# Output projections as three products of 16-bit halves, VectorE making the low half, turns unrolled

### Which function is being tuned?

```python
def attn(xin):                      # block 0, stage A
    ...
    p = jax.nn.softmax(scores, axis=-1)
    o = jnp.einsum('bhqk,bhkd->bhqd', p, v)
    o = jnp.transpose(o, (0, 2, 1, 3)).reshape(Bs, Lx, Cx)
    return o @ Wproj.T + bproj
x = x + attn(_ln(x) * (scale1 + 1.0) + shift1) * gamma1
h = _gelu_tanh((_ln(x) * (scale2 + 1.0) + shift2) @ Wfc1.T + bfc1)   # stage M
x = x + (h @ Wfc2.T + bfc2) * gamma2
...
y = jnp.einsum('bhts,bhsd->bhtd', attn, v_exp)                       # block 1, stage C
out = y.transpose(0, 2, 1, 3).reshape(B, T, C) @ Wo.T
return x + out
```

### What was edited?

The weights of both projections are split once into 16-bit high and low halves (VectorE, in turns 0 and 4, scaled by WS = 64). ScalarE's copy of the transposed output becomes a 16-bit one, the high half; a new VectorE step, `outputs_low`, subtracts it from the PSUM values and writes the low half. The projection is then six 16-bit matmuls in place of two 32-bit ones, and waits for the low half. The factor 1/WS goes into the two VectorE steps that read the result. The loop is gone: all 23 turns are written out with constant waits, and the table that told which steps free a PSUM bank is replaced by a record of the last holder (`take`). Elsewhere the steps and their order stay.

```diff
-        def turns(eng, body, before_loop=None):
-
-
-            for t in range(PEEL):
-                body(t, t % 2)
-            if before_loop:
-                before_loop()
-            with eng.Fori(PEEL, LOOP_END - 1, 2) as t:
-                body(t, PEEL % 2)
-                body(t + 1, (PEEL + 1) % 2)
-            for t in range(LOOP_END, LAST):
-                body(t, t % 2)
+            return [s for s, k in OFF.items() if 0 <= turn - k < NB]
+
+        def turns(body):
+
+            for t in range(LAST):
+                body(t)
...
-                act.copy(oT[stage][:].rearrange("p j q -> p (j q)"), G[:, BANK["ot"], col:col + C]
+                act.copy(oT[stage][0][:].rearrange("p j q -> p (j q)"), G[:, BANK["ot"], col:col + C]
                          ).then_inc(sems[stage, "oe"], 1)
...
+                if turn == 0:
+                    split(w_out["A"], w_proj[:], WS, 1)
...
+                if turn == 4:
+                    split(w_out["C"], w_o1[:], WS, 5)
...
+            def outputs_low(stage, b, both):
+
+                for s, n in both:
+                    dve.wait_ge(sems[s, "oe"], n + 1)
+                dve.wait_ge(sems[stage, "oe"], b + 1)
+                wait(dve, sems[stage, "o"], b)
+                col = 0 if stage == "A" else C
+                dve.tensor_tensor(oT[stage][1][:].rearrange("p j q -> p (j q)"), G[:, BANK["ot"], col:col + C],
+                                  oT[stage][0][:].rearrange("p j q -> p (j q)"), ALU.subtract
+                                  ).then_inc(sems[stage, "ol"], 1)
+
             def add_attention(b):
 
                 dve.wait_ge(sems["C", "o"], b + 1)
-                dve.tensor_tensor(xrow(b), G[:, BANK["o_C"], 0:C], xrow(b), ALU.add).then_inc(sems["C", "res"], 1)
+                dve.scalar_tensor_tensor(xrow(b), G[:, BANK["o_C"], 0:C], 1.0 / WS, xrow(b), ALU.mult, ALU.add
+                                         ).then_inc(sems["C", "res"], 1)
...
                 if "M2" in on_:
-                    gated("M", b["M2"], "fc2", "fc2", 1.0 / WS, parity("M2", par))
+                    gated("M", b["M2"], "fc2", "fc2", 1.0 / WS)
                 statistics("A1", turn + 1)
+                both = [(s[0], b[s]) for s in ("C3", "A3") if s in on_]
+                if "C3" in on_:
+                    outputs_low("C", b["C3"], both)
                 if "A3" in on_:
-                    gated("A", b["A3"], "o_A", "o", 1.0, parity("A3", par))
+                    outputs_low("A", b["A3"], both)
+                if "A3" in on_:
+                    gated("A", b["A3"], "o_A", "o", 1.0 / WS)
                 statistics("C1", turn + 1)
                 statistics("M1", turn + 1)
...
+            held = {}
+
+            def take(use, batches):
+
+                bank, steps = HOME[use]
+                for done, n in held.get(bank, ()):
+                    pe.wait_ge(done, n)
+                held[bank] = [(sems[stage, step], b + 1) for stage, b in batches.items() for step in steps.split()]
...
-            def output(stage, b, w, turn):
-
-                pe.wait_ge(sems[stage, "oe"], b + 1)
-                bank_free(pe, "o_" + stage, turn)
-                for j in range(J):
-                    ins = pe.matmul(G[:, BANK["o_" + stage], 0:C], oT[stage][:, j, :], w[:, j, :], start=(j == 0), stop=(j == J - 1))
+            def output(stage, b):
+
+                pe.wait_ge(sems[stage, "ol"], b + 1)
+                if b == 0:
+                    pe.wait_ge(w_split, 4 if stage == "A" else 12)
+                take("o_" + stage, {stage: b})
+                for i, (x_, w) in enumerate(passes(oT[stage], w_out[stage])):
+                    for j in range(J):
+                        ins = pe.matmul(G[:, BANK["o_" + stage], 0:C], x_[:, j, :], w[:, j, :],
+                                        start=(i == 0 and j == 0), stop=(i == 2 and j == J - 1))
                 ins.then_inc(sems[stage, "o"], 1)
```

More of the change, by code:

```diff
@@ L85, in block_pair @@
         w_o1 = sb("w_o1", [128, J, C])
+        w_out = {s: [sb(f"w_out_{s}{n}", [128, J, C], F16) for n in "hl"] for s in "AC"}
         p_all = sb("p_all", [128, 2, 2 * 2 * 512])
@@ L167, in block_pair @@
         on = {s: sb(f"on_{s}", [128, C]) for s in "AC"}
-        oT = {s: sb(f"oT_{s}", [128, J, 128]) for s in "AC"}
+        oT = {s: [sb(f"oT_{s}{n}", [128, J, 128], F16) for n in "hl"] for s in "AC"}
         xg = {s: sb(f"xg_{s}", [128, C]) for s in "AM"}
@@ L203, in wait @@
         def wait(eng, s, n):
-            if isinstance(n, int) and n <= 0:
+            if n <= 0:
                 return
             eng.wait_ge(s, n)
-        USES = {
[7 rows of a table removed]
[L219 to L223, removed]
-        }
@@ L225, in block_pair @@
[L225 to L240, removed]
@@ L242, in stages @@
-        def stages(turn):
-            return [s for s, k in OFF.items() if not isinstance(turn, int) or 0 <= turn - k < NB]
-        def turns(eng, body, before_loop=None):
-            for t in range(PEEL):
-                body(t, t % 2)
-            if before_loop:
-                before_loop()
-            with eng.Fori(PEEL, LOOP_END - 1, 2) as t:
-                body(t, PEEL % 2)
-                body(t + 1, (PEEL + 1) % 2)
-            for t in range(LOOP_END, LAST):
-                body(t, t % 2)
+        HOME = {
+            "xt_A": (0, "x32"), "v": (0, "v"), "fc1b": (0, "ub"), "pv_C": (0, "ou"),
+            "ot": (1, "oe ol"), "o_A": (1, "upd"), "fc1a": (1, "ua"), "qkv": (1, "tmp v"), "tr_k": (1, "evk"),
+            "ut_C": (1, "on"),
+            "fc2": (2, "upd"), "qk": (2, "tmp"), "pv_A": (2, "ou"), "ut_A": (2, "on"),
+            "xt_MC": (3, "x32"), "ct": (3, "cev"), "o_C": (3, "res"), "tr_q": (3, "evq"),
+            "p0": ("S0", "e0"), "s0": ("S0", "m0"),
+            "p1": ("S1", "e1"), "tr": ("S1", "evq"), "s1": ("S1", "m1"),
+        }
@@ L259, in at @@
+        BANK = {use: bank for use, (bank, _) in HOME.items()}
+        def stages(turn):
+            return [s for s, k in OFF.items() if 0 <= turn - k < NB]
+        def turns(body):
+            for t in range(LAST):
+                body(t)
         def at(b):
-            return bass.ds(b, 1) if not isinstance(b, int) else slice(b, b + 1)
+            return slice(b, b + 1)
         def xrow(b):
@@ L336, in turn_sp @@
                                  ).then_inc(y_out, 16)
-            turns(sp, turn_sp)
+            turns(turn_sp)
             sp.wait_ge(y_out, 16 * NB)
@@ L393, in low_gelu, with turn_pool @@
                 pool.tensor_tensor(GLo[:], Z[:], GH[:], ALU.subtract).then_inc(sems["M", "glo"], 1)
-            def turn_pool(turn, par):
+            def turn_pool(turn):
                 on_ = stages(turn)
@@ L419, in turn_pool @@
                     low_gelu(b["M1"])
-            turns(pool, turn_pool)
+            turns(turn_pool)
         @block.scalar
@@ L567, in evacuate_C, with turn_act @@
                     act.copy(dst[:, H * 32:], G[:, BANK["tr_k"], 0:KV * 32].bitcast(U32)).then_inc(sems["C", "evk"], 1)
-            def turn_act(turn, par):
+            def turn_act(turn):
                 on_ = stages(turn)
@@ L629, in turn_act @@
                 if "C1" in on_:
-                    evacuate_C(b["C1"], parity("C1", par), "k")
-                    evacuate_C(b["C1"], parity("C1", par), "q")
+                    evacuate_C(b["C1"], "k")
+                    evacuate_C(b["C1"], "q")
                 if "M1" in on_:
@@ L640, in _ @@
             act.wait_ge(p_dve, ADA1)
-            turns(act, turn_act)
+            turns(turn_act)
         @block.vector
@@ L827, in head_scales @@
                 wait(dve, sems["A", "tmp"], b)
-                if isinstance(b, int) and b == 0:
+                if b == 0:
                     dve.wait_ge(p_act, 2)
@@ L963, in turn_dve @@
                     dup_A(b["A1"])
-                if isinstance(turn, int):
-                    later_setup(turn)
+                later_setup(turn)
                 if "C1" in on_:
@@ L995, in turn_dve @@
                     shift_low("A", b["A1"])
-            turns(dve, turn_dve)
+            turns(turn_dve)
         @block.tensor
@@ L1066, in hide, with scores @@
                                   start=(half == 0), stop=False, skip_group_check=True)
-            def scores(stage, b, par, k, masked, turn):
+            def scores(stage, b, k, masked):
                 pe.wait_ge(sems[stage, "evq"], b + 1)
@@ L1072, in scores @@
                     pe.wait_ge(sems[stage, "evk"], b + 1)
-                bank_free(pe, f"s{k}_{stage}", turn)
+                take(f"s{k}", {stage: b})
                 if stage == "C":
@@ L1084, in scores, with shifted @@
                         tk = KT + (4 * k + t if stage == "A" else k)
-                        ins = pe.matmul(S[k][:, r, t * 128:(t + 1) * 128], tiles(stage, par, 4 * k + t, 1)[rows],
-                                        tiles(stage, par, tk, 1)[rows], start=not added, stop=True,
```

(127 more changed lines are left out.)

80 lines of the change are left out of this document (37 added, 43 removed), and 7 rows, old and new, of the table USES.

### What did one profiled run look like?

How to read it: one execution, slowest core, us unless ns; L and a number is a source line. 1 busy time by engine, 2 the same in 40 slices (tenths; PEclk the granted TensorE clock), 3 DMA queues, 4 the chain that set the end, 5 groups by cost and what they waited for, 6 DMA issues and landing times. The chain is left out here.

```text
span 491.2 us, 12103 instructions
## 1 busy us (share of the span) xinstructions
PE 382.6 (78%) x4109; PEld 264.7 (54%) x4109; DVE 348.9 (71%) x974; ACT 305.7 (62%) x643; POOL 153.5 (31%) x203
## 2 busy tenths in 40 slices
PE   0277464768787979898898989898989889778655
PEld 0252333446565656666665757576666657455432
DVE  2626759575568697988879797979797876776441
ACT  1012344555757687877879797979797786773332
POOL 2001111133425253444352525344353325322100
PEclk9997677759597999999999999999999999988577
DMA  7931010101010100101010100101010100000000
GB/s 228 372 119 28 22 44 2 45 1 43 1 47 1 45 1 4 55 4 56 4 54 11 44 31 24 53 1 53 3 56 5 55 16 23 33 13 1 13 13 21
DMA packets 14710, 20.21 MB, mean 41 GB/s; under 512 B 3204, under 2 KB 9512, under 8 KB 14408
## 3 DMA queue, kind: packets, MB, share of 16 engines
q1 hardware_dynamic: 12582, 17.17, 10.6%
q10 hardware_dynamic: 2082, 2.44, 1.5%
HBM read 17.18 MB, written 2.16 MB: 39 GB/s over the span
## 5 line engine op out<-in xcount | busy, mean ns | idle before, releaser
L509 ACT ACTIVATE p_all<-scores 128x1024 f32<-128x1024 f32 x64 | 65.4, 1066 | 10.4 <-PE scores L1098 10.4
L380 POOL TENSOR_TENSOR stkA<-tmpA,stkA 128x256 f16<-128x256 f32 x32 | 21.4, 688 | 117.8 <-ACT stkA L514 117.8
L393 POOL TENSOR_TENSOR gl<-z,gh 128x1024 f16<-128x1024 f32 x16 | 34.1, 2131 | 62.3 <-ACT gh L544 58.4
L528 ACT ACTIVATE u<-general,b_fc 128x128 f32<-128x128 f32 x128 | 36.8, 384 | 11.4 <-PE general L1158 11.4
L887 DVE TENSOR_REDUCE mx_A<-scores 128x8 f32<-128x1024 f32 x32 | 37.7, 1220 | 2.8 <-PE scores L1085 1.3
L496 ACT ACTIVATE sq<-general 128x512 f32<-128x512 f32 x16 | 9.6, 597 | 47.4 <-PE general L1173 47.4
L887 DVE TENSOR_REDUCE mx_C<-scores 128x8 f32<-128x1024 f32 x32 | 37.6, 1216 | 0.4 <-PE scores L1085 0.3
L1145 PE MATMUL general<-w_fc2h,gh 128*128 128x256 f16 x128 | 37.0, 289 | 0.9 <-POOL gl L393 0.8
L1145 PE MATMUL general<-w_fc2h,gl 128*128 128x256 f16 x128 | 36.6, 286 | 0.0
L1145 PE MATMUL general<-w_fc2l,gh 128*128 128x256 f16 x128 | 36.5, 285 | 0.0
L1158 PE MATMUL general<-xh_M,w_fc1h 128*128 128x128 f16 x256 | 35.3, 220 | 1.3 <-POOL xl_M L358 0.7
(11 more groups left out here) (202 smaller groups left out, 1145.7 us busy)
## 6 DMA issues: line engine op xcount, KB each, us to landing
gb_A<-gamma_rows SPq DMA_DIRECT2D x16, 256.0 KB, 3.3
gb_M<-gamma_rows SPq DMA_DIRECT2D x16, 256.0 KB, 3.5
raw_fc<-in_wfc SPq DMA_DIRECT2D x2, 1024.0 KB, 9.0
out<-x_res SPq DMA_DIRECT2D x16, 128.0 KB, 1.7
x_res<-in_x SPq DMA_DIRECT2D x1, 1792.0 KB, 15.9
p_all<-in_wada SPq DMA_DIRECT2D x4, 256.0 KB, 8.3
p_all<-in_wada SPq DMA_DIRECT2D x2, 512.0 KB, 9.0
raw_qkv<-in_wqkv ACTq DMA_DIRECT2D x1, 768.0 KB, 8.6
```

The lines of the kernel that those rows point to most:

```text
L380: pool.tensor_tensor(stkA[:, k, :, 16 + 16 * k:32 + 16 * k], tmpA[:].rearrange("p (k h d) -> p k h d", k=2, d=D)[:, k], stkA[:, k, :, 0:16 ...
L393: pool.tensor_tensor(GLo[:], Z[:], GH[:], ALU.subtract).then_inc(sems["M", "glo"], 1)
L509: act.activation(P[stage][:, k], S[k][:], ACT.Exp).then_inc(sems[stage, f"e{k}"], 1)
L528: ins = act.activation(U[:, k, :], G[:, BANK["fc1" + ab], (k % 4) * 128:(k % 4 + 1) * 128], ACT.Identity, bias=b_fc1[:, k:k + 1], scale=1. ...
```

### What were the times without the change?

| quantity | value |
|---|---|
| time, median of 3 (lowest to highest) | 497.24 us (495.31 to 498.27) |
| the profiled execution: its time, its span | 493.04 us, 491.2 us |
| mean granted clock of TensorE | 0.909 |
| busy: PE (matmul), VectorE (DVE), ScalarE (ACT), GpSimd (POOL) | 382.6, 348.9, 305.7, 153.5 us |
| PE on the two output projections | 20.0 + 19.9 us, 64 + 64 records of 128x256 f32, mean 438 ns |
| start of the qk_A row transfer in turns 7 to 15 | 184.75, 207.94, 231.12, 254.25, 277.34, 300.46, 323.56, 346.49, 369.51 us |

### Faster or slower?

Change in run time: +3.2%.

The changed kernel takes 512.31 us (median of 4, 509.39 to 513.81) against 496.48 us for the kernel before beside it: a ratio of 1.0325, 95% interval 1.028 to 1.0371. It is slower by 15.8 us. The profiled execution took 513.59 us, its span is 511.8 us, the mean granted clock 0.918.

The account below looks back on a forecast made before the run. Bound by a ring of short handovers, not one full engine: nine full turns 10 us, three turns without C3 2, ends 2, weight splits 2, loop giving back under 1; sum +15, 14 kept, so 511 us, range 503 to 517.

Parts of the forecast that it names:

- The ring of handovers: In the full turns, short handovers between engines set the turn; what delays qkv of A on TensorE delays the turn.
- Where the low halves would end: VectorE's two subtractions end near 255.1 us; A's projection starts 1.4 us later, qkv 1.1; nine full turns give 10 us.
- What TensorE saves: At each projection, six 16-bit matmuls take 0.66 us where the 32-bit form took 0.97, so 0.3 us less.
- The written-out turns: Replacing the loop by written-out turns gives back under 1 us in all.
- The turns with A's projection and without C's: Three turns without C3 have one subtraction, costing 0.7 us each, 2 us together.
- the weight splits: The two splits of projection weights on VectorE cost about 1 us each, 2 us together.
- The turns at both ends: The turns at the start and end of the kernel lose perhaps 2 us.
- The other side: TensorE's order sets the turn and subtractions come early enough: 32 projections save 0.3 us each, about 487 us; faster 0.06.

Follow-up runs that it names:

- second profile: The profiled execution when the changed kernel was measured again, unedited, beside the kernel before: median 513.08 us, ratio 1.0338 (1.0299 to 1.0377).

### Why was the prediction right, and where its terms were off?

**The main cause.** The projection of A has to wait for its low half, and VectorE makes that only after `upd_M`, the statistics and the low half of C. TensorE idles 1.35 us there in most full turns, qkv of A starts 1.10 us later, the squares and VectorE's root chain start late, and the turn grows from 23.12 to 24.13 us. Three runs show it. With the subtractions left in place but not waited for, the turn fell to 22.72 us and the kernel took 494.69 us. With the 32-bit projections of old made to wait for two idle subtractions in the same place, the turn was 24.30 us and the kernel took 512.68 us, as long as the changed one. With the low halves moved ahead of `upd_M`, all else equal, the turn was 23.33 us and the kernel took 497.85 us.

Over five kernels with all turns written out, the turn follows the start of qkv almost to the hundredth (usual values of the full turns; `cmax_A` is VectorE's last step on the row maxima):

| kernel | first qkv matmul after the end of `cmax_A`, us | turn, us |
|---|---|---|
| 16-bit projections that do not wait for the low half | 0.94 | 22.72 |
| 32-bit projections that do not wait | 1.23 | 23.03 |
| 16-bit, low halves ahead of `upd_M` | 1.53 | 23.33 |
| changed | 2.33 | 24.13 |
| 32-bit projections that wait | 2.50 | 24.30 |

**The forecast of slower, 511 us, held.** Measured were 512.31 us, a ratio of 1.0325 (1.028 to 1.0371).

**The ring of handovers rather than a full engine.** Right. In the changed kernel TensorE is 8.8 us less busy and the span is 20.6 us longer. What the table shows is the ring: a later start of one step lengthens the turn by the same amount. A handover has a price of its own: in turn 10 of the changed kernel's first profile the subtraction for A ended at 266.06 us (265.65 + 0.41), and TensorE's first weight load behind it began at 266.33, 0.27 us later; in seven of the nine full turns of the second profile it was 0.17 to 0.19 us. The Trainium skill (Perfetto Trace Analysis, the summary of the profiler window per engine type) says that the window of a VectorE instruction leaves out the semaphore's way to the waiting engine; the time between these two rows agrees with that, but it is no fixed sum: in the kernel whose 32-bit projection waited for a subtraction with both inputs in SBUF, TensorE started 0.05 us after that subtraction's end (238.90 to 238.95).

**Where the low halves would end and what that delays.** The prediction let them start at the end of the statistics, take 0.42 us each some 0.38 us apart, and put qkv of A 1.1 us later. Measured: 0.41 us each, 0.32 us apart in that turn 10, and the first qkv matmul usually 2.33 us after VectorE's last step on the maxima (2.30 in that turn), where it was 1.23 us (253.47 to 254.70), so 1.10 us later. Other waits took up none of it: the turn grew by 1.10 us from the 23.03 us of the written-out kernel, and by 1.01 from the 23.12 of the kernel before, since writing the turns out gives back 0.09. Nine turns by the changed kernel's second profile grew by 9.3 us (216.94 less 207.66), forecast 10.

**What TensorE saves.** Forecast 0.31 us a projection, measured 0.32 (0.97 to 0.65). It is real: without the wait the 16-bit form made the turn 0.31 us shorter than the 32-bit one with the same written-out turns, 22.72 against 23.03 us. Only one of two projections pays, though. That of C is shortened as well, but the turn gained 0.31 us and not 0.6, as the prediction said in the words that it ends in waits of later steps. The two savings were not tried apart; the table has the start of A's qkv earlier by 0.29 us, nearly the whole gain. The Trainium skill (FP8 and Floating Point Precision, TensorE Precision Notes) says that a true 32-bit product is four passes through the array. Three passes in place of four would be an estimate of 0.73 us; the trace shows 0.65 us, so more was saved than the passes alone.

**VectorE's work.** Its 0.8 us a turn cost nothing in the full turns: with and without the two subtractions, nobody waiting for them, the turn was 22.72 us. The prediction took the 0.74 us of idle time ahead of `upd_A` as filled, and it was. Over the whole kernel the medians of these two are 3.2 us apart (494.69 and 491.53), and what part of that is the subtractions' stays open.

**Terms that were off.** The full turns came out as forecast; the rest of the sum did not, and its terms partly cancelled. That the total was only 1.8 us short of the 15.8 us owes something to that.

- The written-out turns were put at under 1 us of gain; alone they gave 2.9 us (493.89 against 496.79 us, ratio 0.9928, 0.9891 to 0.9966). The profiled executions do not show where: against the kernel before, the written-out one is 3.6 us behind at the row transfer of turn 7 (188.37 against 184.75), gains 0.5 us in nine turns and 2.8 us after turn 16 (96.0 against 98.8), in one execution each. The kernel before was profiled in an execution 3.4 us under its median.
- The turns with A's projection and without C's were put at 2 us for three turns (there are five, turns 2 to 6), and the weight splits at 2 us. Up to turn 7 the changed kernel was 3.9 us behind the kernel before in its second profile (188.70 against 184.75), but the kernel in which only the turns are written out already was 3.6 us behind. So these two terms together cost 0.3 us there, not 4, net of what the faster projections gave back. In its first profile the changed kernel was 8.2 us behind at that point; its slower matmuls in turn 0 (7.0 against 4.3 us in the second) are 2.7 us of that.
- The turns at both ends were put at 2 us. From turn 16 to the end the changed kernel took 100.4 and 104.3 us in its two profiles, the written-out one 96.0: 4.4 to 8.3 us more, the larger figure with a granted clock of 0.89 where the others had 1.00. Which wait sets the end was not traced.

**The other side.** The rival said that TensorE's saving would give 487 us. The kernel that takes the saving without the low half took 491.53 us, 5.3 us less than the kernel before, and 2.9 of these are what writing the turns out gave alone. So the saving exists, but it is about 2.4 us and not 10, and only if nothing waits for the low half.

### What carries over to other kernels?

Before replacing a slow form of a step by a faster one that needs one more input, look at who makes that input and what stands ahead of it in that engine's order; the price is the end of that queue less the old start of the step, here 1.4 us a turn for a saving of 0.3. An engine may have idle time enough for the new work and the change still lose, so read the start that the consumer gets and not the sum of busy time. And when a new producer is slow to come, move it up in its engine's order first: here that alone took the kernel from 513.08 to 497.85 us, of which 6.7 us lie in the nine full turns.

### What did the runs show of the hardware?

- Two 32-bit matmuls of 128x256 held TensorE for 0.97 us, six 16-bit ones for 0.65 us, both at a granted clock of 1.00 over the stretch (the 2.4 GHz level).
- The loop of two turns per pass cost about 0.1 us a turn, by one execution of each kernel: the distances of the row transfers in it were 23.09 to 23.19 us, and 23.02 to 23.04 us in the same turns with all of them written out.
- The subtraction that reads PSUM and writes the low half was followed by TensorE's weight load after 0.17 to 0.19 us in most full turns and after 0.26 or 0.27 us in the others, in the changed kernel and in the one with the low halves first; the one that reads SBUF alone was followed by the weight load of a 32-bit projection after 0.05 or 0.06 us. Which part of the instructions makes the difference was not tried.
- With all turns written out TensorE's wait ahead of its first transposes in turn 0, which the profile puts down to nothing but issue, grew from 9.5 us to between 10.95 and 11.39 us, over seven executions of six kernels. The instruction queues moved 0.44 and 0.16 MB before and 0.59 and 0.20 MB in the changed kernel. That the longer code is the cause was not tried.
- In turn 0 the same 32-bit matmuls with 16 columns took 3.43 and 3.57 us in one execution of the changed kernel, 1.85 and 2.46 us in another, and 2.26 and 1.94 us in the kernel before. The granted clock over these rows was 1.00 both in the slow one (34.45 to 41.2 us) and in the kernel before (32.06 to 36.03 us): it alone does not tell how fast matmuls go there.
- In one execution of the changed kernel the granted clock fell to 0.67 from 268 to 273 us, TensorE being busy all that time: a qkv matmul of 128x512 took 0.63 us there and 0.38 just ahead (267.13 us), and that turn took 25.83 us. The same turn of another execution took 24.16 us at 1.00. TensorE had stood still for 1.36 us before the fall, but it does so in all full turns of this kernel but the last, at 1.35 to 1.44 us, and in them the clock stayed. Why it fell in this one is open.
